# Sum pass of layer 1: one-hots on ScalarE, adds in two halves on VectorE, every fourth weighing on VectorE

**Profiler page.** One profiled execution on the slowest core, in us unless ns is written; L12 is line 12 of the kernel. 1 busy time (PEld: TensorE's weight loads), 2 busy tenths in 40 slices (PEclk: granted clock), 3 DMA queues, 4 the chain that ended last, 5 costly groups with the idle time before them and its releaser, 6 DMA issues. The chain is left out here.

```text
span 6691.4 us, 123917 instructions
## 1 busy us (share of the span) xinstructions
PE 5450.2 (81%) x24338; PEld 4136.8 (62%) x24339; DVE 3984.5 (60%) x12035; ACT 2228.7 (33%) x5672; POOL 3131.4 (47%) x2825
## 2 busy tenths in 40 slices
PE   0879998899979998899779987777777258888797
PEld 0668887788868887788667776444444123335556
DVE  3746655556646565444374335777777478787563
ACT  1535555455545555344313312222222110001221
POOL 0414442344414443455430003777777058888442
PEclk7989999999989999999999988888788579999998
DMA  8636663565536654566540014999999335552001
GB/s 180 127 81 121 119 120 76 109 123 116 114 77 118 122 116 84 104 130 124 109 132 0 0 60 151 310 308 310 313 312 313 65 113 166 166 167 74 7 0 43
DMA packets 607436, 883.37 MB, mean 132 GB/s; under 512 B 76226, under 2 KB 479952, under 8 KB 607172
## 3 DMA queue, kind: packets, MB, share of 16 engines
q1 hardware_dynamic: 416612, 543.23, 26.7%
q0 software_dynamic: 190688, 338.64, 25.5%
HBM read 589.34 MB, written 292.30 MB: 132 GB/s over the span
## 5 line engine op out<-in xcount | busy, mean ns | idle before, releaser
L1467 POOL DMA_INDIRECT edge_sums<-both_e_comb,both_e_sidx x600 | 954.4, 1591 | 1320.1 <-ACT both_e_comb L1515 785.9
L2049 POOL DMA_INDIRECT scores_rows<-kv_d,scores_idx x848 | 834.1, 984 | 909.2 <-ACT scores_idx L1221 651.3
L2099 PE MATMUL scores_qe_ps<-Q,scores_hotT 125*128 x1696 | 720.6, 516 | 285.8 <-DVE scores_prod L2112 243.9
L1263 POOL TENSOR_TENSOR sum_wr<-sum_rows,MK_SC 128x264 f32<-128x264 f32 x848 | 602.1, 721 | 295.6 <-DMA sum_rows<-v_steps_d 210.4
L1276 PE MATMUL sum_sums_ps<-sum_wr,sum_hot 128*125 128x264 f32 x1696 | 550.2, 423 | 154.4 <-POOL sum_wr L1263 131.8
L2099 PEld LDWEIGHTS scores_qe_ps<-Q,scores_hotT 125*128 125x128 f32 x1696 | 324.7, 238 | 486.0 <-issue 467.0
L769 PE MATMUL both_hid_ps<-both_hbT,m_W 128*128 128x250 f32 x2400 | 613.2, 378 | 6.6 <-ACT both_hbT L667 6.6
L791 PE MATMUL both_ff_ps<-m_W,both_gelu 128*125 128x256 f32 x2400 | 616.4, 379 | 0.4
L1276 PEld LDWEIGHTS sum_sums_ps<-sum_wr,sum_hot 128*125 128x125 f32 x1696 | 251.0, 186 | 453.4 <-POOL sum_wr L1263 358.6
L1467 POOL DMA_INDIRECT edge_sums<-last_e_comb,last_e_sidx x200 | 319.8, 1599 | 359.3 <-ACT last_e_comb L1515 184.1
L2112 DVE TENSOR_TENSOR scores_prod<-scores_rows,scores_qe_ps 128x256 f32<-128x256 f32 x848 | 355.4, 419 | 191.2 <-DMA scores_rows<-kv_d,scores_idx 157.0
(11 more groups left out here) (617 smaller groups left out, 11269.0 us busy)
## 6 DMA issues: line engine op xcount, KB each, us to landing
v_steps_d<-scores_rows SPq DMA_DIRECT2D x212, 528.0 KB
sum_rows<-v_steps_d SPq DMA_DIRECT2D x212, 528.0 KB, 3.5
both_e_rows<-xn_d SPq DMA_DIRECT2D x600, 128.0 KB, 2.8
both_e_srow<-src_steps SPq DMA_DIRECT2D x75, 512.0 KB, 6.3
last_e_rows<-xn_d SPq DMA_DIRECT2D x200, 128.0 KB, 5.8
both_qin<-q_d SPq DMA_DIRECT2D x75, 250.0 KB
q_d<-both_q SPq DMA_DIRECT2D x75, 250.0 KB
scores_rows<-kv_d,scores_idx POOLq DMA_INDIRECT x848
```

The source lines that it names most:

```text
L1263: pool.tensor_tensor(heads(wr[:, slot, :]), heads(rows[:, u // LOAD, u % LOAD, :]), w.unsqueeze(2).to_broadcast([EP, H1, HEAD + 1]), ALU.m ...
L1467: pool.indirect_dma_start(self.acc[u % REPLICAS], bass.IndirectOffsetOnAxis(ap=self.sidx[:, b, u:u + 1], axis=0), self.comb[:, b % self.de ...
L2049: pool.indirect_dma_start(rows[:, u, :], None, kv_d, bass.IndirectOffsetOnAxis(ap=idx[:, u // 4, u % 4:u % 4 + 1], axis=0)).then_inc(ring[ ...
L2099: pe.matmul(qe[:, u % 4, 0:D], hotT[:, u % 2, :], tile_of(Q, n[u % 4]), start=True, stop=True).then_inc(s["q_ps"], 1)
```

**Old kernel.**

| what | us |
|---|---|
| time, median of 3 runs | 6707.2 (6704.0 to 6710.53) |
| profiled execution | 6693.12, its span 6691.4 |
| sum pass, first weighing to last | 5416.1 to 6103.6 |
| busy in 5700 to 5800: PE, VectorE, GpSimd, ScalarE | 79.98, 79.79, 87.71, 0.00 |

**Task.**

```python
ex = jnp.exp(score - m[dst])
z = jax.ops.segment_sum(ex, dst, num_segments=n)
attn = ex / z[dst]
agg = jax.ops.segment_sum(v[src] * attn[:, :, None], dst, num_segments=n)
```

**Patch.** VectorE's one-hot instruction is dropped. ScalarE makes each one-hot instead as Relu(1 - |rel - node|): four Abs of 125 columns, each with one column of `rel` as its bias, then one Relu over the 500 columns. VectorE adds each bank in two halves of 132 columns with a semaphore for each half, so that a half waits for the same half of the step before. VectorE also weighs every fourth step, two groups of four steps ahead of its adds; GpSimd weighs the other three. The weighed rows have 16 places. A table of the weights' rows for VectorE is loaded first, and the first and the last turn of 16 steps are written out ahead of and behind the loop.

```diff
@@ -1203,7 +1203,7 @@
 
 
 SUM_SLOTS = 8
-SUM_LAG = 4
+WEIGH_SLOTS = 16
 HOT_AHEAD = 8
 LOAD, LOADED = 4, 4
 
@@ -1226,78 +1226,140 @@
 
 
 
     hold = G["hold"]
-    per = UNROLL // LOAD
-    sems = dict(hot=0, weighted=0, summed=SUM_SLOTS, added=SUM_SLOTS, cleared=0, **{f"in{k}": 0 for k in range(LOADED)})
+    groups, half = UNROLL // LOAD, VW // 2
+    turns, more = STEPS // UNROLL, LOAD - 1
+    sems = dict(table=0, apart=0, hot=0, weighted=0, weighted_v=0, summed=0, added_a=0, added_b=0, cleared=0,
+                **{f"in{k}": 0 for k in range(LOADED)})
     with phase(nc, "sum1", sems) as (block, s, sb, ps):
         rows = sb("rows", [EP, LOADED, LOAD, VW])
-        hot = sb("hot", [EP, UNROLL, TP])
-        wr = sb("wr", [EP, SUM_SLOTS, VW])
+        apart, hot = sb("apart", [EP, 2, LOAD, TP]), sb("hot", [EP, UNROLL, TP])
+        e_last = sb("e_last", [1, STEP_COLS // LOAD], I32)
+        wr = sb("wr", [EP, WEIGH_SLOTS, VW])
         sums = ps("sums", SUM_SLOTS)
+        def weigh(eng, u, e):
+            def heads(t):
+                return t.rearrange("p (h e) -> p h e", h=H1)
+            w = tile_of(weights, e)
+            return eng.tensor_tensor(heads(wr[:, u % WEIGH_SLOTS, :]), heads(rows[:, u // LOAD % LOADED, u % LOAD, :]),
+                                     w.unsqueeze(2).to_broadcast([EP, H1, HEAD + 1]), ALU.mult)
+        def turned(eng, body):
+            body(0)
+            with eng.Fori(1, turns - 1) as j:
+                body(j)
+            body(turns - 1)
 
         @block.sync
         def _(sp):
+            sp.dma_start(e_last[:].rearrange("a (k g) -> a k g", k=STEP_BLOCKS),
+                         G["step_edges"].rearrange("(a k) (g u) -> a k g u", a=1, u=LOAD)[:, :, :, more],
+                         allow_slow_non_contiguous=True).then_inc(s["table"], 16)
             def loads(j):
-                for k in range(per):
-                    if not isinstance(j, int):
-                        hold(sp, s["weighted"], UNROLL * (j - 1) + (k + 1) * LOAD)
+                for k in range(groups):
+                    if not isinstance(j, int) or j:
+                        hold(sp, s["weighted"], more * (groups * (j - 1) + k + 1))
+                        hold(sp, s["weighted_v"], groups * (j - 1) + k + 1)
                     sp.dma_start(rows[:, k].rearrange("p s d -> p (s d)"),
-                                 v_d[bass.ds(per * j + k, 1)].rearrange("a p n -> (a p) n")).then_inc(s[f"in{k}"], 16)
-            blocks_of_steps(sp, loads)
+                                 v_d[bass.ds(groups * j + k, 1)].rearrange("a p n -> (a p) n")).then_inc(s[f"in{k}"], 16)
+            turned(sp, loads)
 
         @block.gpsimd
         def _(pool):
-            regs = [pool.alloc_register(f"sum_e{i}") for i in range(4)]
-
-            def heads(t):
-                return t.rearrange("p (h e) -> p h e", h=H1)
-
-            with pool.Fori(0, STEPS // UNROLL) as j:
+            regs = [pool.alloc_register(f"sum_e{i}") for i in range(LOAD)]
+            def weights_of(j):
                 for u in range(UNROLL):
-                    step, slot = UNROLL * j + u, u % SUM_SLOTS
-                    if u % 4 == 0:
+                    step = UNROLL * j + u
+                    if u % LOAD == 0:
                         e = load_four(nc, pool, regs, T["e"], step, ETILES - 1)
                         hold(pool, s[f"in{u // LOAD}"], 16 * j + 16)
-                    hold(pool, s["summed"], step + 1)
-                    w = tile_of(weights, e[u % 4])
-                    pool.tensor_tensor(heads(wr[:, slot, :]), heads(rows[:, u // LOAD, u % LOAD, :]),
-                                       w.unsqueeze(2).to_broadcast([EP, H1, HEAD + 1]), ALU.mult
-                                       ).then_inc(s["weighted"], 1)
+                    if u % LOAD == more:
+                        continue
+                    if not isinstance(j, int) or j:
+                        hold(pool, s["summed"], step - WEIGH_SLOTS + 1)
+                    weigh(pool, u, e[u % LOAD]).then_inc(s["weighted"], 1)
+            turned(pool, weights_of)
+        @block.scalar
+        def _(act):
+            def matrices(j):
+                for i in range(groups):
+                    step, b = UNROLL * j + LOAD * i, i % 2
+                    for k in range(LOAD):
+                        last = act.activation(apart[:, b, k, :], T["nodes"][:], ACT.Abs, bias=T["rel"][:, bass.ds(step + k, 1)],
+                                              scale=-1.0)
+                    last.then_inc(s["apart"], 1)
+                    act.wait_ge(s["apart"], groups * j + i + 1)
+                    if not isinstance(j, int) or j:
+                        act.wait_ge(s["summed"], step - UNROLL + LOAD)
+                    act.activation(hot[:, LOAD * i:LOAD * i + LOAD, :], apart[:, b], ACT.Relu, bias=G["ones"][:, 0:1], scale=-1.0
+                                   ).then_inc(s["hot"], 1)
+            turned(act, matrices)
 
         @block.tensor
         def _(pe):
-            with pe.Fori(0, STEPS // UNROLL) as j:
+            def products(j):
                 for u in range(UNROLL):
-                    step, slot = UNROLL * j + u, u % SUM_SLOTS
-                    if u % 4 == 0:
-                        pe.wait_ge(s["hot"], 4 * j + u // 4 + 1)
-                    pe.wait_ge(s["weighted"], step + 1)
-                    pe.wait_ge(s["added"], step + 1)
-                    pe.matmul(sums[0:TP, slot, 0:VW], hot[:, u, :], wr[:, slot, :], start=True, stop=True
+                    step, slot, g = UNROLL * j + u, u % SUM_SLOTS, groups * j + u // LOAD
+                    if u % LOAD == 0:
+                        pe.wait_ge(s["hot"], g + 1)
+                    if u % LOAD == more:
+                        pe.wait_ge(s["weighted_v"], g + 1)
+                    else:
+                        pe.wait_ge(s["weighted"], more * g + u % LOAD + 1)
+                    if not isinstance(j, int) or j or u >= SUM_SLOTS:
+                        pe.wait_ge(s["added_a"], step - SUM_SLOTS + 1)
+                        pe.wait_ge(s["added_b"], step - SUM_SLOTS + 1)
+                    pe.matmul(sums[0:TP, slot, 0:VW], hot[:, u, :], wr[:, u % WEIGH_SLOTS, :], start=True, stop=True
                               ).then_inc(s["summed"], 1)
+            turned(pe, products)
 
         @block.vector
         def _(v):
-            n_regs = [v.alloc_register(f"sum_n{i}") for i in range(4)]
-            v.memset(acc[:], 0.0).then_inc(s["cleared"], 1)
-            v.wait_ge(s["cleared"], 1)
-
-            def add(step, u, n):
-                a = tile_of(acc, n)
-                v.wait_ge(s["summed"], step + 1 + SUM_SLOTS)
-                v.wait_ge(s["added"], step + SUM_SLOTS)
-                v.tensor_tensor(a, a, sums[0:TP, u % SUM_SLOTS, 0:VW], ALU.add).then_inc(s["added"], 1)
-
-            for k in range(0, HOT_AHEAD, 4):
-                one_hot_of_four(v, T, hot, k, k).then_inc(s["hot"], 1)
-            with v.Fori(0, STEPS // UNROLL) as j:
+            n_regs, e_regs = ([v.alloc_register(f"sum_{k}{i}") for i in range(LOAD)] for k in ("n", "w"))
+            for c in (slice(0, half), slice(half, VW)):
+                v.memset(acc[:, :, c], 0.0).then_inc(s["cleared"], 1)
+            v.wait_ge(s["cleared"], 2)
+            def add(j, u, n):
+                step, first = UNROLL * j + u, isinstance(j, int) and j == 0 and u == 0
+                v.wait_ge(s["summed"], step + 1)
+                for done, c in (("added_a", slice(0, half)), ("added_b", slice(half, VW))):
+                    a = tile_of(acc, n)[:, c]
+                    if not first:
+                        v.wait_ge(s[done], step)
+                    v.tensor_tensor(a, a, sums[0:TP, u % SUM_SLOTS, c], ALU.add).then_inc(s[done], 1)
+            def weigh_last(j, i, e):
+                later = not isinstance(j, int) or j
+                v.wait_ge(s[f"in{i}"], 16 * j + 16)
+                if later:
+                    v.wait_ge(s["summed"], UNROLL * (j - 1) + LOAD * i + LOAD)
+                weigh(v, LOAD * i + more, e).then_inc(s["weighted_v"], 1)
+            v.wait_ge(s["table"], 16)
+            e = load_four(nc, v, e_regs, e_last, 0, ETILES - 1)
+            weigh_last(0, 0, e[0])
+            weigh_last(0, 1, e[1])
+            def sums_of(j):
+                final = isinstance(j, int) and j == turns - 1
+                e = load_four(nc, v, e_regs, e_last, groups * j + 2, ETILES - 1)
                 for u in range(UNROLL):
-                    step = UNROLL * j + u
-                    if u % 4 == 0:
-                        v.wait_ge(s["summed"], step + HOT_AHEAD - 12 + SUM_SLOTS)
-                        one_hot_of_four(v, T, hot, step + HOT_AHEAD, u + HOT_AHEAD).then_inc(s["hot"], 1)
-                        n = load_four(nc, v, n_regs, T["n"], step, NT - 1)
-                    add(step, u, n[u % 4])
+                    if u % LOAD == 0:
```

(6 more changed lines are left out.)

**After the run.** New time over old: 1.0036, so close to no change.

The changed kernel takes 6727.3 us (median of 8 runs, 6723.27 to 6735.53) beside 6705.12 us for the kernel before in the same session. The ratio is 1.0036, 95% interval 1.0025 to 1.0047: slower by a third of a per cent. The whole difference lies in the sum pass. From its first add to its last the pass took 686.0 us before and 708.9 us after, 22.9 us more, against 22.2 us between the medians; what comes behind it took 577.1 and 577.4 us. (The two profiled executions differ by 36 us: the pass also began 12 us later in the one of the changed kernel, and another execution of that same program began it 10 us earlier than this one.)

A forecast was written before the change was run, and what follows sets the result against it. VectorE was taken to bound the sum pass at about 2.6 us a group (halves 2.0, weighing 0.35 to 0.55, registers 0.2). Saving 212 x 0.64 = 136 us, less some 5 us for the start, gave 6578 us, between 6535 and 6645.

The forecast's parts named there:

- VectorE as the pace: Sum pass: VectorE sets the pace, at about 2.6 us per four steps after the change, with the other engines close.
- Half adds and weighing: VectorE in the sum pass: four steps cost 2.0 us for the half adds plus 0.35 to 0.55 us for its weighing.
- The load of registers: VectorE in the sum pass: register loading, no longer hidden behind a one-hot, costs perhaps 0.2 us per four steps.
- GpSimd's relief: GpSimd in the sum pass: weighings stretched by the one-hot, 628 to 1132 ns; three plus some sharing take 1.9 to 2.3 us.
- ScalarE as the pace: Rival in the sum pass: ScalarE held back, about 3.3 us a group, kernel 6720 us; chance of slower 0.05.
- The start: Start of the sum pass: a table, two memsets and the written-out turns give back some 5 us of the gain.

**Why the prediction was wrong.**

**The main cause.** The kernel became slower by 22 us (6727.3 beside 6705.12 us) because VectorE, which sets the pace of the pass, lost the instruction that hid its register work and got a second set of registers to load. In the changed kernel it stands idle 0.51 us ahead of each group of four steps and 2.28 us at each turn of 16, 3.8 us of 13.44 us, while its sequencer loads registers and works out addresses. That is more than the whole change saved: a turn took 12.99 us before, and without the idle time it would take 9.6 us now. With both sets of registers loaded once ahead of the pass, and every instruction on data kept at its size (the kernel then leaves out the choice of the node tile and of VectorE's weights), the adds took 475.5 us instead of 708.9 us. Two runs that leave nothing out agree: one faster load a turn took 42 us off the adds, and one more load a group put 64 us on.

**VectorE as the pace: right.** In both kernels VectorE never waits for TensorE's sums behind the first four adds of the pass: the operation that waits for them starts at most 0.06 us after the record ahead of it. Four changes to VectorE's register loads alone each moved the time.

**Half adds and weighing: right in size.** The forecast gave four steps 2.0 us for eight halves and 0.35 to 0.55 us for the weighing, 2.4 us. A turn of 13.44 us less 3.81 us of gaps leaves 9.63 us, 2.41 us a group. The same halves follow each other by 0.50 us, as forecast, but only in part for the reason given. The forecast took 0.21 us of it to be the time until a result may be read; with registers that never change the same halves followed each other by 0.40 us, so some 0.1 us belongs to the register operation ahead of each add.

**The load of registers: the step that failed.** The forecast gave it "perhaps 0.2 us" a group, 0.8 us a turn; it measured 3.8 us a turn. The difference of 3.0 us in 53 turns is 159 us, and the forecast (6578 us) missed the time (6727.3 us) by 149. The 0.2 us came from no row of the profile. Three things make up the 3.8 us:
- The load of node tiles ahead of a group: 0.34 us for the load, 0.15 us for the register operation behind it, another register operation for the first address and the time between them, 0.75 us from the load's start to the first add. The last half of the group before covers the beginning of it; 0.51 us stays open. Before, the one-hot's 1.05 us lay over this work, so taking it away and weighing in its place (0.43 us alone, 0.56 in the mean) gave back next to nothing: 0.97 us from the one-hot's start to the next add before, 0.9 to 1.1 us of gap and weighing after.
- VectorE's weighing brings its own load at each turn, which the forecast left out. It took 0.97 us where the others take 0.34, because it starts two elements behind a multiple of four. With the table moved by two elements and nothing else, the kernel took 6676.85 us, 0.25% less than the kernel before (6693.47 us in that session), so this one offset decided on which side the change ended.
- The branch and the register operation at a turn, which the one-hot had hidden too and the forecast left out. They are the smallest part: with no registers to load, a turn's gap was 0.20 us.

**GpSimd's relief: not needed.** GpSimd was busy 88 us of 100 before, and the change took a quarter of its weighings. With all weighings back on GpSimd, no weighing, table or register load for it on VectorE, and the rest of the change kept, the kernel took 6568.38 us, 1.9% less than before. GpSimd's 628 ns a step fit into that pace, and it was the one-hot on VectorE that had stretched them to up to 1132 ns: in the kernel before, the 432 weighings that ran beside no one-hot took at most 631 ns. The change without VectorE's weighing was thus worth 125 us (6693.47 us before in that session); that this is near the 129 us forecast for the whole change is chance. VectorE's weighing with its load put 148 us on the adds, which turned the gain into a loss.

**ScalarE as the pace: not seen.** The forecast's way to a slower kernel was a ScalarE that takes 3.3 us a group. The tile view of the changed kernel has an Abs at 384 ns and a Relu at 712 ns:

```profile
L1301 ACT ACTIVATE sum_hot<-sum_apart,ones x212: 711/712/715, 5425.5 to 6133.1; 128x500 f32<-128x500 f32 x106
L1295 ACT ACTIVATE sum_apart<-nodes,step_rel x848: 382/384/401, 5424.2 to 6132.5; 128x125 f32<-128x125 f32 x170
```

Four Abs in a row took 1.25 us, so a group takes 1.96 us where the forecast expected about 2.3. ScalarE kept up even at 9.0 us a turn, the pace with both sets of registers loaded once, where it was busy 83 us of 100.

**The start: no matter.** From the end of the pass before to the first add it took 17.7 us before and 18.3 us after, not 5 us more.

**What to carry to other kernels.**

When an instruction is taken off the engine that sets the pace, look at what its sequencer does under that instruction: register loads, addresses, the branch of a loop. Here a load of 0.35 us cost nothing while a one-hot of 1.05 us ran, and 0.51 us a group stood open without it; the profile, which counts only work on data, showed that as a wait for TensorE or as "issue". Move work to such an engine only with the price of its registers in the sum, start each load of four registers at a multiple of four elements, and place loads where a long instruction still runs, as the kernel before did. No run tried the changed kernel with its loads placed so.

**What was not expected of the hardware.**

- A load of four 32-bit registers from SBUF took 0.34 us from a start at a multiple of four elements, and 0.97 us (median of the changed kernel) from a start two elements behind one. The very first such load, from element 0 of the same table, took 0.355 us; the next, from element 2 and with no branch ahead of it, 0.970 us. With the table moved by two elements the two changed places: 0.983 us for the first, from element 2, and 0.348 us for the next, from element 4. No run has a start one or three elements behind a multiple of four. The Trainium skill ("Runtime: NRT & Kernel Launch", section "Instruction fetch mechanics") gives about 200 ns for each register, where it speaks of the register loads that the runtime adds. No run here shows those; from SBUF the 0.97 us are 243 ns a register, and the 0.34 us are 86.
- An address that depends on a loaded register costs time inside a chain of adds: the wait sits on the register operation, and the add is issued 0.1 us after that. With fixed registers the same half followed itself by 0.40 us instead of 0.50 us.
